# Two buffers instead of one for the weighted expert rows that a scatter-add sends out

## The edit

`yo` has two halves, used in turn. ACT writes half j % 2 once the scatters up to tile j-2 have landed. POOL reads half s % 2; its own waits, on the landing of scatter s-1 and on the weighting of tile s, stay, and so does the place of the scatter in its stream. The extra half takes 1 KB in each partition.

```diff
-        yo = sb("yo", [P, D])
+        yo = sb("yo", [P, 2, D])
...
                     pool.wait_ge(s_weighed, s + 1)
-                    pool.indirect_dma_start(out[:, :], bass.IndirectOffsetOnAxis(ap=sid[:, s:s + 1], axis=0), yo[:, :], None,
+                    pool.indirect_dma_start(out[:, :], bass.IndirectOffsetOnAxis(ap=sid[:, s:s + 1], axis=0), yo[:, s % 2, :], None,
...
                 def weigh(j):
                     act.wait_ge(s_down_ready, j + 1)
-                    if positive(j):
-                        act.wait_ge(s_scattered, j * 16)
-                    act.activation(yo[:, :], yx_y, ACT.Copy, scale=wslot[:, bass.ds(j, 1)]).then_inc(s_weighed, 1)
+                    if j > 1:
+                        act.wait_ge(s_scattered, (j - 1) * 16)
+                    act.activation(yo[:, j % 2, :], yx_y, ACT.Copy, scale=wslot[:, bass.ds(j, 1)]).then_inc(s_weighed, 1)
```

## The program it belongs to

```python
# x: (8, 512, 256) f32, 4096 tokens of width 256; 8 experts, hidden width 1024, top 2
xn = layernorm(x)

def mamba(x, ...):                       # 8 batches of 512 tokens, 16 states per channel
    x_ssm, x_gate = split(x @ in_proj_w.T + in_proj_b)
    x_conv = silu(depthwise_conv4(x_ssm) + conv_b)
    Bm, Cm = split(x_conv @ bc_w.T + bc_b)
    dt = softplus(x_conv @ dt_w.T + dt_b)
    # per step: h = h * exp(dt * A) + dt * Bm * x_conv;  y = sum_n(h * Cm) + x_conv * D
    out = (scan(...) * silu(x_gate)) @ out_w.T + out_b
    return layernorm(out + x) * ln_g + ln_b

def moe(x, ...):
    logits = silu(x @ rw1 + rb1) @ rw2 + rb2
    w = softmax of the two largest logits of a token, 0 elsewhere
    h = silu(x @ we1[e] + be1[e])        # for each expert e
    return x + sum_e(w[e] * (h @ we2[e] + be2[e]))

out = x + mamba(xn) + moe(xn)
```

## The kernel as it stood

| what | value |
|---|---|
| median of 3 runs | 923.11 us |
| the profiled execution's own time, and its span | 921.83 us, 919.7 us |
| DVE busy | 783.9 us (85%) |
| PE busy | 785.5 us (85%) |
| ACT busy | 663.4 us (72%) |
| POOL busy | 599.1 us (65%) |
| DVE's states: L947, L954, L961, 128 times each | 157.3, 293.7, 156.6 us |
| chain that ended last, by engine | DVE 30%, PE 23%, ACT 14%, DMA 11%, issue 11% |
| weighting, L820, 71 times | 33.0 us busy, 464 ns each |
| scatter from issue to landing, min/median/max | 2.7/6.4/9.9 us |

### Profiler output for the unedited kernel

One profiled execution on the slowest core, in us unless ns is written; L12 is line 12 of the kernel. 1 busy time (PEld: TensorE's weight loads), 2 busy tenths in 40 slices (PEclk: granted clock), 3 DMA queues, 4 the chain that ended last, 5 costly groups with the idle time before them and its releaser, 6 DMA issues.

```text
span 919.7 us, 14382 instructions
## 1 busy us (share of the span) xinstructions
PE 785.5 (85%) x4533; PEld 631.8 (69%) x4533; DVE 783.9 (85%) x774; ACT 663.4 (72%) x1134; POOL 599.1 (65%) x384
## 2 busy tenths in 40 slices
PE   3994959988999899898998899989889998999942
PEld 2661747867777778677876777677768776778831
DVE  6817947999989978997899889989899889989993
ACT  1433678878689768976897869887888778869920
POOL 3570425767577757776678847885688477758861
PEclk9995879999999999999999999999999999999986
DMA  9949536667577856787658866785678586977541
GB/s 286 390 167 294 200 144 230 200 202 244 189 238 209 253 191 226 208 260 238 223 184 247 275 182 213 224 286 172 222 212 276 180 256 196 265 226 235 186 91 24
DMA packets 81928, 201.02 MB, mean 219 GB/s; under 512 B 7936, under 2 KB 41216, under 8 KB 81728
## 3 DMA queue, kind: packets, MB, share of 16 engines
q1 hardware_dynamic: 61424, 171.46, 53.4%
q0 software_dynamic: 19168, 26.59, 15.2%
q10 hardware_dynamic: 1264, 2.05, 0.7%
HBM read 174.38 MB, written 26.61 MB: 219 GB/s over the span
## 4 chain that ended last, share of the span: by engine, by line
DVE 30%; PE 23%; ACT 14%; DMA 11%; issue 11%; POOL 3%; DVEq 0%; ACTq 0%; POOLq 0%; SPq 0%
DVE ps_drive L954 11%; PE ps_up L1248 9%; DVE ring L961 7%; DMA out<-yo,sid 6%; DVE ps_drive L947 6%; PE ps_yx L1262 5%; PE ps_fr L1179 4%; ACT L805 4%; ACT da L778 3%; DMA out<-xtok 3%; DVE xx L928 2%; DMA bc_scratch<-sp 1%; PE ps_fr L1204 1%; PE ps_up L1242 1%; POOL y L598 1%
## 5 line engine op out<-in xcount | busy, mean ns | idle before, releaser
L598 POOL TENSOR_TENSOR y<-y,ring 128x1024 f32<-128x1024 f32 x126 | 323.0, 2563 | 65.6 <-ACT y L769 52.5
L954 DVE TENSOR_TENSOR_SCAN ps_drive<-da,ps_drive 128x1024 f32<-128x1024 f32 x128 | 293.7, 2295 | 37.3 <-ACT da L778 33.6
L1248 PEld LDWEIGHTS ps_up<-xgt,w1s 128*128 128x128 f32 x2272 | 280.5, 194 | 18.2 <-issue 9.9
L1248 PE MATMUL ps_up<-xgt,w1s 128*128 128x128 f32 x2272 | 280.0, 277 | 0.0
L1262 PE MATMUL ps_yx<-w,ht 128*128 x1136 | 272.7, 384 | 0.0
L1262 PEld LDWEIGHTS ps_yx<-w,ht 128*128 128x128 f32 x1136 | 207.7, 193 | 29.2 <-issue 5.0
L587 POOL DMA_INDIRECT out<-yo,sid x71 | 116.4, 1639 | 128.3 <-ACT yo L820 99.2
L805 ACT ACT_TABLE_LOAD x143 | 183.5, 1283 | 2.5
L947 DVE TENSOR_TENSOR ps_drive<-ps_u,rep 128x1024 f32<-128x1024 f32 x128 | 157.3, 1229 | 25.0 <-DMA rep<-bc_scratch 16.2
L778 ACT ACTIVATE da<-gd,col 128x511 f32<-128x511 f32 x256 | 168.3, 710 | 0.0
L961 DVE TENSOR_TENSOR ring<-ps_drive,rep 128x1024 f32<-128x1024 f32 x128 | 156.6, 1223 | 3.9
(11 more groups left out here) (172 smaller groups left out, 710.5 us busy)
## 6 DMA issues: line engine op xcount, KB each, us to landing
w1s<-in_we SPq DMA_DIRECT2D x71, 1024.0 KB, 7.4
rep<-bc_scratch SPq DMA_DIRECT2D x128, 512.0 KB, 4.8
w<-in_we SPq DMA_DIRECT2D x8, 1024.0 KB, 12.0
w<-in_x SPq DMA_DIRECT2D x8, 512.0 KB, 11.2
xn_scratch<-da SPq DMA_DIRECT2D x8, 512.0 KB, 7.1
out<-w POOLq DMA_DIRECT2D x8, 512.0 KB, 6.5
xnt_scratch<-xx SPq DMA_DIRECT2D x8, 512.0 KB, 5.6
xx<-xnt_scratch SPq DMA_DIRECT2D x8, 512.0 KB, 3.2
```

The source lines that it names most:

```text
L598: pool.tensor_tensor(y[:, :, :], y[:, :, :], ring[:, g % RING, :, :], ALU.add).then_inc(s_sum, 1)
L954: dve.tensor_tensor_scan(states, da[:, g % DECAYS, :, :].rearrange("p k l -> p (k l)"), states, 0.0, ALU.mult, ALU.add).then_inc(s_scanned, 1)
L1248: mm = pe.matmul(bank[:, c * P:(c + 1) * P], w1s[:, q, k, at:at + P], xgt[:, k, :], start=False, stop=(c == 3 and k == KD - 1))
```

## Forecast, written ahead of the run

DVE was taken to bound the main part, so only its stalls could shrink: some 5 us at batch ends plus perhaps 1 us before the taps, less about 1.5 us, made 4.5 us off 923.1 us: 918.6 us, range 911.5 to 923.5 us.

## Timing with the edit

Change in run time: -1.2%.

The changed kernel took 912.25 us (median of 6 runs, 910.63 to 914.12), the kernel before 923.43 us in the same session (6 runs, 920.87 to 925.2). The ratio is 0.9883, with a 95% interval of 0.9857 to 0.9909: 11 us or 1.2% faster. The profiled execution took 913.16 us, with a span of 911.0 us, against 921.83 us and 919.7 us before; the two profiled executions are thus 8.7 us apart, less than the medians.

What follows compares the result with a forecast made beforehand.

Steps and rivals of the forecast that it cites:

- What bounds the kernel: Main part: DVE runs its states back to back; time can fall only by its stalls, about 55 us in sum.
- Most of ACT's waits are slack: ACT's 20 waits for the previous scatter, 31.5 us: most cost nothing, since ACT has idle time behind them.
- the shorter stalls before the convolution's taps: DVE's 9.2 us of stalls for the convolution's first tap from ACT: perhaps 1 us comes back.
- The term for the batch ends: ACT's wait shortly before a batch ends delays next decays: 0.5 to 1.5 us at 7 ends, some 5 us back.
- one pair of batch ends: Weighting waited 1.45 us, DVE stalled 5.09 us; it waited 0.41 us, DVE stalled 3.18 us: the wait is passed on.
- what would be left of a stall: DVE's stall at a batch end: the remaining 3 us are ACT's and PE's own chain and stay.
- The difference of 1.9 us between two stalls: Two batch ends: 1.9 us more DVE stall for 1.0 us more wait, read as the wait being passed on.
- The 1.5 us that were to be lost again to another wait: Where ACT's earlier work meets another wait, PE being as busy as DVE: about 1.5 us lost again.
- The chance on the slower side: Weight loads and scatters fall with `rep` loads: 7 stalls grow by half, 8 us, about 926.5 us; slower by over 0.2%: 0.10.
- POOL's earlier sends: POOL still sends scatters one after the other; they come sooner by the weighting (0.47 us) and its hand-over at most.

## Review

### Why the change gained 11 us, more than twice what was predicted

The prediction was 918.6 us, 4.5 us less than before, with a range of 911.5 to 923.5 us. Measured were 912.25 us against 923.43 us, 11.2 us less: the direction was right, and the gain more than twice the forecast.

**The main cause.** The weighting on ACT stood in line behind the landing of the scatter before it. In steps 4 to 7 of a batch that wait lies on a chain ACT, PE, ACT that makes the next batch's first decays, and DVE, which bounds the kernel, waits for them. With two halves that wait is gone. With the shorter wait in steps 4 to 7 alone the kernel took 911.6 us, with it in the other steps alone 923.1 us, against 924.8 us before: the late steps carry all of the gain. That the waits count by their place is shown by these two runs; the chain ACT, PE, ACT is read from the traces, and no run cuts it at one link. (Batches are counted from 0 to 7, steps from 0 to 8.)

**What bounds the kernel: right.** The prediction said that DVE bounds the main part and that the time can only fall by its stalls. From the first scan of batch 1 to that of batch 7 the changed kernel took 8.9 us less in the trace, and DVE's stalls for decays ahead of the first scans of these six batches fell by 9.3 us (24.6 to 15.3 us).

**Most of ACT's waits are slack: right, and more so than said.** With the shorter wait in steps 4 to 7 alone ACT still waited 32.8 us for scatters and the kernel was as fast (911.6 us) as the changed one (912.25 us), which has a single such wait, in the last batch. Of the 32.8 us, 25.5 us stand in steps 8 and 1, more than the 16.9 us there in the kernel before. The prediction gave 1 us to the shorter stalls before the convolution's taps; that kernel kept 10.7 us of them and lost nothing that can be measured.

**The term for the batch ends: the step that failed.** The prediction took 0.5 to 1.5 us at each of 7 batch ends, 5 us in all, and took 1.5 us off again for other waits. The traces of the two kernels show 9.3 us at six ends, and the medians 11.2 us in all. It was mis-sized, in these ways.

- It was read from one pair of batch ends, and what would be left of a stall, 3 us, was taken from the smaller of the two. All six stalls stood in the trace, 24.6 us, and what was left of them is 15.3 us, 2.55 us each on average.
- It looked at ACT's last wait before a batch's end only. Waits as early as step 4 seem to count too. In batch 5 of the kernel before, ACT waited 1.43 us in step 4 and for no scatter in steps 5 to 7; PE then idled 3.14 us ahead of a projection and not 1.60 us as in the changed kernel, and DVE's stall at the batch's end was 3.69 us and became 2.65 us. This is one place in two traces, without a run of its own.
- A wait of ACT was taken as passed on once. It can be passed on with more: where ACT waited 1.45 us, PE idled 2.44 us and not 0.88 us, its granted clock then fell to 0.52 (the 1.2 GHz level), and the next eight matmul passes took 3.49 us and not 1.89 us. The difference of 1.9 us between two stalls (5.09 and 3.18 us), on which the prediction built, had this in it. In batches 1 and 2, the two with such a drop in steps 4 to 7, the waits and the added pass time make 1.15 + 1.43 and 1.45 + 1.60 us, against 3.4 and 3.1 us that came back.
- The 1.5 us that were to be lost again to another wait are neither shown nor ruled out. DVE's waits for `rep` rose by 2.2 us and batch 4 took 0.6 us more, but those before the taps fell by 3.8 us where 1 us was expected. PE, as busy as DVE (85%), was not what took time back: at the batch ends its waits for ACT's silu became shorter (8.4 to 5.3 us over batches 1 to 6).
- The profiled execution of the kernel before, at 921.8 us, was faster than most: 29 runs of that kernel had a median of 924.75 us, from 919.5 to 929.1 us. The trace of the kernel with the second half and the old wait, profiled at 928.8 us, its slowest run, shows lower-clock stretches in steps 5 to 7 of five of its batches, not two. So 8.7 us lay between the two traces and 11 us between the medians.

**How the gain is shared.** With PE's idle time filled in steps 5 and 7 of every batch but the last, with matmuls whose result is not used, the kernel of before took 921.7 us against 924.3 us (ratio 0.9981, 0.9962 to 1.0001), and the changed kernel 912.4 us, as without filling. So some 2 us of the 11 us are the clock, with an interval that just touches nothing, and the remaining 9 us (921.7 to 912.4 us) came back by the shorter wait with the clock held up in both kernels. The traces split alike: of the 9.3 us of stalls at the six batch ends, the filling alone took 2.5 us. That the clock falls after some of PE's idle times, and that the passes behind then take nearly twice as long (3.49 us for 1.89 us), is shown; that it costs time in the median is likely and not settled. Over the 29 runs of the kernel before, a lower mean granted clock went with a longer time only loosely (correlation -0.49).
The Trainium skill, page "TensorE: Matmul & The Clock Gate", section "HAM oscillation — how this bites in real kernels", says that a matmul loop that waits between its pieces can fall back to the lower clock each time and start the next piece cold. The traces here agree that it can, with 0.52 and 0.50 granted after idle times of 2.4 and 3.3 us, but not that it does so each time: 1.00 was granted after 0.88 us, and after 3.14 us as well.

**The chance on the slower side did not come true.** The prediction gave a chance of 0.10 to a slower kernel, with DVE's seven stalls for `rep` (rows that the products of a state need and that come by DMA) grown by 8 us. They rose from 16.2 to 18.4 us. They vary by as much between kernels of equal time (14.6 us with the shorter wait in steps 4 to 7 alone, 18.4 us with it in all steps).

**Where the other explanations stand.** The second half with the old wait took 924.6 us against 924.8 us, so that it isn't the addresses or the memory. POOL's waits for the weighting halved in the trace (98.3 to 49.6 us), and its waits for the landing of the scatter before took their place (26.2 us); no wait of DVE in either trace is put down to POOL, so nothing there says that DVE gained from POOL's earlier sends. No run moved the sends alone.

**What keeps the rest.** The stalls of 2.1 to 3.0 us at the batch ends stay with no wait for a scatter near them. What remains there is taken to be ACT's and PE's own work between the last step and the first decays; no run here tested that or tried to shorten it.

### What to carry to other kernels

A wait on an engine with idle time is worth what the work behind it is worth: follow the wait to the bounding engine, and price it by its place in the loop, since 25.5 us of waits in two steps cost nothing here, while in four others 6.6 us (in the trace of the kernel before, last batch left out) went with the whole 11 us. When such a wait holds up TensorE, add what its clock loses after the longer idle time, and look at several runs before taking one trace's stalls as the size of the gain. Two buffers were enough here, where a scatter landed in at most 9.5 us in the changed kernel and a step takes about 10.7 us (96 us for 9 steps), and the order of the transfers stayed strict.

### What the hardware showed that I had not expected

TensorE's clock fell after idle times as short as 2.15 and 2.44 us, and in step 3 of some batches after 1.87 us, in a kernel that keeps it 85% busy, and came back some 3.5 us (end of batch 2) to 7 us (step 5 of batch 5, with the wait left as before in steps 4 to 7) later. The length of the idle time alone doesn't tell: in the same trace of the kernel before the clock stayed at 1.00 after 3.14 us, and fell to 0.50 in step 3 of batch 6 after an idle time of 1.87 us that stands at the same line in five other batches without a fall:

```profile
762.70 0.39 PE L1242 MATMUL ps_up<-sel,bpart 96*128 96x512 bf16 x1 [1.87 <-ACT xgt L785]
```

```profile
764.00:766.00 2.00, 2.00 (x11) 1.85 (x10) 1.97 (x3) 1.98 (x4) 0.99 (x1) 0.50 0.49 176
```

Whether it falls differs from batch to batch and from run to run in the same place. The runs of the kernel before lie from 919.5 to 929.1 us, those of the changed one from 910.6 to 914.1 us, but this spread is not shown to be the clock's: with the idle times filled, the kernel of before still took from 919.4 to 925.4 us.
